# Cutting the inverse of a head pair's row sums into four pieces on VectorE, in an attention block whose order a planner writes

## The chip, the cores and the metric

The kernel runs on the eight cores of one Trainium2 chip. Each core takes one of the eight sequences of the batch, so no core talks to another, and all run the same program on data of the same size. The metric is the device time of the slowest core in microseconds (us).

A core has five engines that work side by side: TensorE (PE, matrix multiplies; its weight loads are listed as PEld), VectorE (DVE), ScalarE (ACT), GpSimd (POOL) and SyncE (SP, which issues the transfers). Each engine takes its instructions strictly in the order in which the program lists them, and engines wait for each other through semaphores.

## What is computed

One transformer-like layer in float16 on x of 8 x 2048 x 1024:

```
xn  = layernorm(x)                                   # no scale, no shift
q, k, v = xn @ wq.T + bq, xn @ wk.T + bk, xn @ wv.T + bv     # 16 heads of 64
attn = softmax(q k^T / 8 + causal mask)              # row sums in float32
s   = (attn @ v) @ wo.T + bo
g   = silu(xn @ weight.T + pooled(xn) @ disha)       # one folded matrix, Weff
out = x + s * g
```

The softmax is not normalised before it multiplies v. The kernel accumulates exp(scores) times v and, with a matrix of ones, the row sums of exp(scores); afterwards the product is multiplied by the inverse of the sums. That inverse is what the change is about.

## The kernel before, in words

The 2048 positions are cut into four chunks of 512 queries (tc = 0 to 3), the 16 heads into eight pairs. A pair of a chunk has a running number k = 8 tc + p, so pairs 8 to 15 belong to chunk 1, 16 to 23 to chunk 2, 24 to 31 to chunk 3. For each pair TensorE multiplies keys by queries (S, line 733) for two key blocks of 128 at a time, ScalarE takes the exponential (E, line 929), GpSimd masks the blocks on the diagonal (line 956), and TensorE accumulates the products with v and the row sums (PV, lines 753, 761 and 766) into the two banks of PSO. Since ScalarE's exponentials set a pace of their own, TensorE fills the time between with "fill" tiles of 32 matmuls (line 721): the projections K, Q, V, the gate G = silu(...), and the output projection O. Fill tiles alternate between the two banks of PSF: tile n + 2 may start only when tile n has been evicted. VectorE evicts the K tiles (line 823), Q (829), V (813) and O (843); ScalarE evicts G (916).

When the last PV of a pair is done, VectorE inverts its row sums. For pairs 8 to 31 this goes in pieces: NRA turns the sums into 16 columns (transpose, line 870); NRB swaps and adds the two halves (two copies, lines 876 and 877, an addition, 879), takes the reciprocal of 16 columns (881) and turns the result back to 512 columns (transpose, 883, into Rb); NRM multiplies PSO by it (893) and writes the normalised product to QA. The first PV of the next pair waits for NRM, since it overwrites PSO.

The order of all instructions on all engines is written by a planner, `schedule()`, which steps a clock of its own and gives each idle engine the next piece of work by fixed costs. On VectorE (`vector()`) a ready eviction goes ahead of anything else; then come the pieces of the inverse; then layer norm, the second half of the O evictions (OM, lines 860 and 864), and the sums that form Weff. A piece that has been started is not interrupted. The order that comes out is fixed when the program is built; on the chip every engine follows it and only the waits vary.

Five times (`GATES`, after pairs 13, 15, 18, 23 and 25) six or eight G tiles are done in one burst, so that ScalarE changes its table only once for them. In the last chunk GpSimd also prepares the residuals of the last output tiles (XB, lines 969 and 971), between two of its masks.

Of the kernel before, what the change touches and what calls it, by code (L numbers as in the profile page):

```python
# [59 lines left out]
TURNED = (1, 2, 3)  # L60
# [15 lines left out]
def schedule():  # L76
# [3 lines left out]
    order, tiles = [], []  # L80
# [11 lines left out]
    def there(what, after=0.0):  # L92
        return done.get(what, NEVER) + after <= clock[0]

    def take(engine, us, what, *token):
        free[engine] = clock[0] + us
        done[what] = clock[0] + us
        if token:
            order.append(token)
# [18 lines left out]
    def o_index(tt, h):  # L118
        return 2 * tt + h
# [165 lines left out]
    def vector():  # L285
        if evictions and tiles[evictions[0]][0] != "G" and there(("tile", evictions[0]), 0.27):
            n = evictions[0]
            w = tiles[n]
            ok = w[0] != "T" or w[1] >= 4
            if w[0] == "O":  # L290
                m = o_index(w[1], w[2])
                ok = m < 4 or there(("ST", m - 4))
            if w[:2] == ("Q", 2):
                ok = there(("WEFF", 15))
            if ok:
                evictions.pop(0)
                take("DVE", 0.77 if w[0] in "KQ" else 0.71, ("ev", n), "EV", n, *w)
                done[w] = free["DVE"]
                if w == ("Q", 3, 7):
                    order.append(("XF",))  # L300
                    done["XF",] = clock[0] + 8.0
                if w == ("V", NTT - 1, 1):
                    order.append(("BO",))
                    done["BO",] = clock[0] + 6.0
                if w[0] == "O":
                    rests.append((n, w[1], w[2]))
                return
        if sums and there(("sums", sums[0]), 0.27):
            k = sums[0]
            for us, piece in ((0.78, "NRA"), (1.75, "NRB")) * (k // 8 in TURNED) + ((0.75, "NRM"),):  # L310
                if (piece, k) not in done:
                    if piece != "NRM" or k // 8 in TURNED or there(("LNK", k), 0.1):
                        take("DVE", us, (piece, k), piece, k)
                    break
            if ("NRM", k) in done:
                sums.pop(0)
            if free["DVE"] > clock[0]:
                return
        soon = min([done.get(("tile", n), NEVER) + 0.27 for n in evictions[:1]] +
                   [done.get(("sums" if k // 8 in TURNED else "LNK", k), NEVER) + 0.27 for k in sums[:1]] + [NEVER])  # L320

        def room(us):

            return not clock[0] < soon < clock[0] + 0.6 * us

        for tt in norms[:2]:
            if ("LNS", tt) not in done:
                if there(("XL", tt)) and there(("LNA", tt - 2)) and room(1.7):
                    take("DVE", 1.75, ("LNS", tt), "LNS", tt)
                    return  # L330
            elif tt == norms[0] and there(("LNR", tt), 0.1) and there(("T-", tt - 2), 0.27) and room(0.65):
                take("DVE", 0.65, ("LNA", tt), "LNA", tt)
                norms.pop(0)
                if tt >= 4:
                    turns.append(tt)
                if 4 <= tt + 2 < NTT and tt >= 4:
                    loads.append(tt + 2)
                return
        if rests:
            n, tt, h = rests[0]  # L340
            if there(("XR", tt)) and room(1.55):
                rests.pop(0)
                take("DVE", 1.6, ("OM", n), "OM", n, tt, h)
                stores.append((n, tt, h))
                return
        if weff and there(("WL", weff[0])) and room(0.68):
            i = weff.pop(0)
            take("DVE", 0.7, ("WEFF", i), "WEFF", i)
            if i + 2 < 2 * ECH:
                reloads.append(i + 2)  # L350
# [54 lines left out]
    order += [("PV", len(bs) - 1)]  # L405
    for n in last[2:4]:
        order.append(("MM", n, 0, ECH - 1))
    order += [("NRA", 31), ("NRB", 31), ("NRM", 31)]
    for n in last[:4]:
        order.append(("MM", n, ECH - 1, ECH))  # L410
    for i, n in enumerate(last):
# [7 lines left out]
def build_program():  # L419
# [106 lines left out]
    with ExitStack() as ctx:  # L526
# [28 lines left out]
        def ps(n):  # L555
            b = bank_of(n)
            return PSF[:, b, :] if b < 2 else PSS[:, b - 2, :]
# [8 lines left out]
        def turned(k):  # L566

            return k + 1 - 8

        def out_buffer(m):  # L570
            return esb[m % 4] if m < 24 else elast[m - 24]
# [199 lines left out]
        def vector_program(dve):  # L771

            for t in ORDER:
# [57 lines left out]
                elif t[0] == "EV" and t[2] == "O":  # L831
                    _, n, _, tt, h = t
                    m = nth[n]
                    c = slice(h * 512, (h + 1) * 512)
                    g = XG[:, tt, 4 * h:4 * h + 4, :].rearrange("p a b -> p (a b)")
                    dve.wait_ge(s_tile, n + 1)
                    dve.wait_ge(s_ev["G"], 2 * tt + h + 1)
                    if m < 24:
                        if m == 0:
                            dve.wait_ge(s_bo, 16)  # L840
                        if m >= 4:
                            dve.wait_ge(s_out[m % 4], 16 * (m // 4))
                        dve.tensor_tensor(esb[m % 4][:], ps(n), bob[:, c], ALU.add).then_inc(s_ev["O"], 1)  # L843
                    else:
                        if m == 30:

                            dve.wait_ge(s_addp, 2)
                        t_m = tlast[(m - 24) % 6]
                        dve.tensor_tensor(t_m[:], ps(n), g, ALU.mult).then_inc(s_ev["O"], 1)
                        if m in BY_DVE:  # L850
                            dve.wait_ge(s_ev["O"], m + 1)
                            dve.wait_ge(s_xb, m - 23)
                            dve.tensor_tensor(out_buffer(m)[:], out_buffer(m)[:], t_m[:], ALU.add).then_inc(s_add, 1)
                elif t[0] == "OM":
                    _, n, tt, h = t
                    m = nth[n]
                    c = slice(h * 512, (h + 1) * 512)
                    g = XG[:, tt, 4 * h:4 * h + 4, :].rearrange("p a b -> p (a b)")
                    dve.wait_ge(s_ev["O"], m + 1)
                    dve.tensor_tensor(esb[m % 4][:], esb[m % 4][:], g, ALU.mult).then_inc(s_mul, 1)  # L860
                    dve.wait_ge(s_mul, m + 1)

                    dve.wait_ge(s_x[tt % 2], 16 * (6 + tt // 2 + 1))
                    dve.tensor_tensor(esb[m % 4][:], esb[m % 4][:], xin[tt % 2][:, c], ALU.add).then_inc(s_add, 1)  # L864
                elif t[0] == "NRA":

                    k = t[1]
                    tc, p = k // 8, k % 8
                    dve.wait_ge(s_pv, sum(8 * (4 * c + 4) for c in range(tc)) + (p + 1) * (4 * tc + 4))
                    dve.transpose(tS[:], PSO[:, 1, :]).then_inc(s_turn, 1)  # L870
                elif t[0] == "NRB":
                    k = t[1]
                    dve.wait_ge(s_turn, turned(k))

                    some = tS[:].rearrange("p (a b) -> p a b", b=32)[:, :, 0]
                    dve.tensor_copy(xS[0:64, :], some[64:128])  # L876
                    dve.tensor_copy(xS[64:128, :], some[0:64]).then_inc(s_inv, 1)  # L877
                    dve.wait_ge(s_inv, 3 * turned(k) - 2)
                    dve.tensor_tensor(xS[:], xS[:], some, ALU.add).then_inc(s_inv, 1)  # L879
                    dve.wait_ge(s_inv, 3 * turned(k) - 1)  # L880
                    dve.reciprocal(rS[:], xS[:]).then_inc(s_inv, 1)  # L881
                    dve.wait_ge(s_inv, 3 * turned(k))
                    dve.transpose(Rb[:], spread).then_inc(s_rb, 1)
                elif t[0] == "NRM":
                    k = t[1]
                    tc, p = k // 8, k % 8
                    if tc in TURNED:
                        R = Rb
                        dve.wait_ge(s_rb, turned(k))
                    else:  # L890
                        R = Rs[k % 2]
                        dve.wait_ge(s_lnk, k + 1)
                    dve.tensor_tensor(QA[tc][:, p, :], PSO[:, 0, :], R[:], ALU.mult).then_inc(s_nrm, 1)
# [134 lines left out]
```

## Time and profile before

| | before |
|---|---|
| median of 3 runs | 527.8 us (527.01, 527.8, 546.92) |
| profiled execution, time | 527.26 us |
| its span, first to last instruction, slowest core (core 4) | 525.7 us |
| spans of the eight cores | 521.0 to 525.7 us |
| busy on core 4: PE, ACT, DVE, POOL | 94%, 66%, 46%, 22% |
| chain of work that ended last | PE 84%, issue 5%, ACT 4%, DVE 4%, DMA 2% |

The third run, 546.92 us, was a disturbed one and is not compared with the others. The profiled execution is of the undisturbed kind; everything below is read from its core 4.

TensorE is nearly always busy, VectorE less than half the time. The chain of work that ended last is followed back from the last instruction, at each step to whatever released it; its share of VectorE is the time in which TensorE, or something that TensorE needed, waited for a VectorE instruction.

### The profile page before, as it was taken

How to read it: one execution, taken by the hardware profiler on the slowest of the kernel's cores; microseconds unless marked ns; L12 is line 12 of the kernel's file. 1: busy time of each engine (PE TensorE's matmuls, PEld its weight loads, DVE VectorE, ACT ScalarE, POOL GpSimd, SP SyncE). 2: the span in 40 equal slices, each digit the busy share in tenths (PEclk: the TensorE clock that was granted, in tenths of full speed). 3: DMA queues.
4: the chain of work that ended last, by engine and by line, in shares of the span. 5: the costliest groups of instructions: out<-in, count | busy, mean ns of one | idle time of the engine just before them, and what ended most of it. 6: DMA issues, size and time to landing. Idle time of an engine off the chain costs nothing.

```text
span 525.7 us, 19908 instructions; the slowest of 8 cores (521.0 to 525.7 us)
## 1 busy us (share of the span) xinstructions
PE 493.1 (94%) x7816; PEld 228.1 (43%) x7816; DVE 243.9 (46%) x435; ACT 349.5 (66%) x415; POOL 117.7 (22%) x157
## 2 busy tenths in 40 slices
PE   4799999999999899999899998999997899999996
PEld 4344444443454454436344434444453344443453
DVE  5256375587631513453033333024400756866655
ACT  3256557777746748884788885687639788787840
POOL 0033342322301202210022221020200522551325
PEclk9999999999999899999899999999999999999999
DMA  7957564266221110530001132011204123233224
GB/s 219 280 138 154 123 178 127 89 128 170 84 82 33 50 42 2 129 75 4 17 27 41 43 93 71 2 42 43 79 19 166 47 99 108 75 123 102 70 74 162
DMA packets 29913, 47.49 MB, mean 90 GB/s; under 512 B 14976, under 2 KB 14976, under 8 KB 29440
## 3 DMA queue, kind: packets, MB, share of 16 engines
q1 hardware_dynamic: 29824, 46.22, 30.2%
q8 instruction: 67, 1.10, 0.9%
q14 instruction: 22, 0.18, 0.1%
HBM read 34.67 MB, written 8.39 MB: 82 GB/s over the span
## 4 chain that ended last, share of the span: by engine, by line
PE 84%; issue 5%; ACT 4%; DVE 4%; DMA 2%; SPq 0%; DVEq 0%; ACTq 0%
PE PSF L721 50%; PE PSS L733 15%; PE PSO L753 13%; PE PSO L766 5%; ACT PT L929 4%; DMA wv_sb<-wv 2%; DVE tS L870 1%; PE PSO L761 1%; PE PSS L721 1%; DVE xS L877 0%; DVE xS L879 0%; DVE xS L876 0%; DVE rS L881 0%; DVE KT L823 0%; ACT L911 0%
## 5 line engine op out<-in xcount | busy, mean ns | idle before, releaser
L929 ACT ACTIVATE PT<-PSS,neg 128x1024 f16<-128x1024 f32 (+1 forms) x320 | 297.9, 983 | 91.9 <-PE PSS L733 91.4
L956 POOL TENSOR_TENSOR PT<-PT,tri_sb 128x256 f16<-128x256 f16 x128 | 90.4, 717 | 390.1 <-ACT PT L929 386.6
L721 PE MATMUL PSF<-XG,wqk 128*32 128x512 f16 x2048 | 131.6, 382 | 0.4 <-issue 0.4
L733 PE MATMUL PSS<-QA,KT 64*128 64x512 f16 (+3 forms) x640 | 101.1, 353 | 10.9 <-ACT PT L929 9.6
L753 PE MATMUL PSO<-PT,Vp 128*32 128x512 f16 (+3 forms) x1280 | 91.4, 355 | 1.4 <-issue 0.5
L721 PEld LDWEIGHTS PSF<-XG,wqk 128*32 128x32 f16 x2048 | 55.6, 97 | 48.9 <-issue 10.6
L733 PEld LDWEIGHTS PSS<-QA,KT 64*128 64x128 f16 x640 | 30.6, 93 | 99.5 <-issue 95.9
L721 PE MATMUL PSF<-wv_sb,XG 128*32 128x512 f16 x1024 | 68.6, 385 | 3.6 <-issue 2.6
L721 PE MATMUL PSF<-wo_sb,QA 128*32 128x512 f16 x896 | 57.8, 380 | 2.6 <-DVE esb L843 1.8
L721 PE MATMUL PSF<-Weff,XG 128*32 128x512 f16 x1024 | 56.7, 379 | 2.3 <-DVE KT L823 1.5
L813 DVE TENSOR_TENSOR Vp<-PSF,bvb 128x512 f16<-128x512 f32 x32 | 21.9, 684 | 75.9 <-PE PSF L721 75.9
L753 PEld LDWEIGHTS PSO<-PT,Vp 128*32 128x32 f16 x1280 | 35.4, 95 | 45.8 <-issue 30.5
L766 PE MATMUL PSO<-PT,ones 128*32 128x512 f16 (+3 forms) x576 | 54.7, 356 | 0.0
L916 ACT ACTIVATE XG<-PSF 128x512 f16<-128x512 f32 x32 | 19.1, 597 | 46.4 <-PE PSF L721 46.4
L829 DVE TENSOR_SCALAR QA<-PSF,bqk 128x512 f16<-128x512 f32 x32 | 23.8, 743 | 54.1 <-PE PSF L721 54.1
L823 DVE TENSOR_SCALAR KT<-PSF,bqk 128x512 f16<-128x512 f32 x32 | 23.7, 740 | 46.2 <-PE PSF L721 46.2
L721 PEld LDWEIGHTS PSF<-Weff,XG 128*32 128x32 f16 x1024 | 31.2, 97 | 27.2 <-issue 4.6
L721 PEld LDWEIGHTS PSF<-wv_sb,XG 128*32 128x32 f16 x1024 | 28.6, 97 | 28.6 <-issue 9.1
L721 PEld LDWEIGHTS PSF<-wo_sb,QA 128*32 128x32 f16 x896 | 23.7, 96 | 25.4 <-issue 7.5
L870 DVE STREAM_TRANSPOSE tS<-PSO 128x512 f32<-128x512 f32 x24 | 17.1, 714 | 36.3 <-PE PSO L766 36.3
L843 DVE TENSOR_TENSOR esb<-PSF,bob 128x512 f32<-128x512 f32 x24 | 16.3, 680 | 32.8 <-PE PSF L721 32.8
L864 DVE TENSOR_TENSOR esb<-esb,xin 128x512 f32<-128x512 f32 x24 | 18.7, 780 | 4.1 <-DVE esb L860 4.1
(53 smaller groups left out, 249.1 us busy)
## 6 DMA issues: line engine op xcount, KB each, us to landing
wqk<-wqk SPq DMA_DIRECT2D x32, 512.0 KB, 3.6
xin<-x SPq DMA_DIRECT2D x24, 256.0 KB, 3.4
out<-esb SPq DMA_DIRECT2D x24, 256.0 KB, 2.3
wbuf<-wT SPq DMA_DIRECT2D x16, 256.0 KB, 3.8
wv_sb<-wv SPq DMA_DIRECT2D x2, 1024.0 KB, 12.2
wo_sb<-wo SPq DMA_DIRECT2D x1, 2048.0 KB, 9.1
out<-elast SPq DMA_DIRECT2D x8, 256.0 KB, 2.3
xfirst<-x SPq DMA_DIRECT2D x2, 512.0 KB, 5.5
```

Source lines behind the costliest of these rows:

```text
L721: ins = pe.matmul(ps(n)[c:c + 32, :], l[:, c:c + 32], r, start=ec == 0, stop=ec == ECH - 1)
L733: ins = pe.matmul(PSS[:, 2 * i + h, off:512], KT[64 * h:64 * h + 64, p, sc * NP:(sc + 1) * NP], QA[tc][64 * h:64 * h + 64, p, off:512], st ...
L753: pe.matmul(PSO[32 * j:32 * j + 32, 0, off:512], Vp[:, sc, p, c:c + 32], PT[u % 8][:, j % 2, off:512], start=sc == 0, stop=sc == 4 * tc + 3)
L766: ins = pe.matmul(PSO[32 * j:32 * j + 32, 1, off:512], ones[:], PT[u % 8][:, j % 2, off:512], start=begin, stop=end)
L813: dve.tensor_tensor(Vp[:, tt, 4 * h:4 * h + 4, :].rearrange("p a b -> p (a b)"), ps(n), bvb[:, h * 512:(h + 1) * 512], ALU.add).then_inc(s ...
L823: dve.tensor_scalar(KT[:, p, tc * 512:(tc + 1) * 512], ps(n), bqk[:, p:p + 1], None, ALU.add).then_inc(s_ev["K"], 1)
L829: dve.tensor_scalar(QA[tc][:, p, :], ps(n), bqk[:, 8 + p:9 + p], None, ALU.add).then_inc(s_ev["Q"], 1)
L864: dve.tensor_tensor(esb[m % 4][:], esb[m % 4][:], xin[tt % 2][:, c], ALU.add).then_inc(s_add, 1)
L870: dve.transpose(tS[:], PSO[:, 1, :]).then_inc(s_turn, 1)
L916: act.activation(g, ps(n), AF.Silu).then_inc(s_ev["G"], 1)
L929: act.activation(PT[u % 8][:, :, off:512], PSS[:, 2 * t[2]:2 * t[2] + 2, off:512], AF.Exp, bias=neg2[:], scale=0.125).then_inc(s_exp, 1)
L956: pool.tensor_tensor(a, a, tri2, ALU.mult).then_inc(s_mask, 1)
```

## The change

NRB is cut in two. The new NRB ends with the reciprocal; the transpose that turns it back becomes a piece of its own, NRC. In the planner NRB's cost goes from 1.75 to 0.98, and NRC costs 0.78; the sum stays what it was but for 0.01. The instructions, their number and the semaphores are the same. What is new is a point at which the planner may put an eviction, after the reciprocal and ahead of the turn back.

```diff
         if sums and there(("sums", sums[0]), 0.27):
             k = sums[0]
-            for us, piece in ((0.78, "NRA"), (1.75, "NRB")) * (k // 8 in TURNED) + ((0.75, "NRM"),):
+            for us, piece in ((0.78, "NRA"), (0.98, "NRB"), (0.78, "NRC")) * (k // 8 in TURNED) + ((0.75, "NRM"),):
                 if (piece, k) not in done:
...
-    order += [("NRA", 31), ("NRB", 31), ("NRM", 31)]
+    order += [("NRA", 31), ("NRB", 31), ("NRC", 31), ("NRM", 31)]
...
                     dve.wait_ge(s_inv, 3 * turned(k) - 1)
                     dve.reciprocal(rS[:], xS[:]).then_inc(s_inv, 1)
+                elif t[0] == "NRC":
+                    k = t[1]
                     dve.wait_ge(s_inv, 3 * turned(k))
                     dve.transpose(Rb[:], spread).then_inc(s_rb, 1)
```

In the new order an eviction stands between reciprocal and turn back at 14 of the 24 pairs: 8, 9, 11, 12, 13, 18, 19, 21 to 26 and 30. At each of the 14 the same eviction stood between the turn back and NRM before. Since the planner steps on from there with other times, the order of TensorE's rows changes too, around pairs 9 to 13 and 28 to 31; the order of ScalarE, of GpSimd and of the transfer queue does not. Two lines were added to the program, so lines above 881 are numbered two higher in the rows of the change (883 becomes 885, 893 becomes 895).

The first place is VectorE at pair 13, just ahead of the first burst of G tiles. Before:

```order
L870 STREAM_TRANSPOSE tS<-PSO 128x512
L876 COPY xS<-tS 64x16
L877 COPY xS<-tS 64x16
L879 TENSOR_TENSOR xS<-xS,tS 128x16
L881 RECIPROCAL rS<-xS 128x16
L883 STREAM_TRANSPOSE Rb<-rS 128x512
L823 TENSOR_SCALAR KT<-PSF,bqk 128x512
L829 TENSOR_SCALAR QA_48<-PSF,bqk 128x512
L893 TENSOR_TENSOR QA_48<-PSO,Rb 128x512
```

The change:

```order
L870 STREAM_TRANSPOSE tS<-PSO 128x512
L876 COPY xS<-tS 64x16
L877 COPY xS<-tS 64x16
L879 TENSOR_TENSOR xS<-xS,tS 128x16
L881 RECIPROCAL rS<-xS 128x16
L823 TENSOR_SCALAR KT<-PSF,bqk 128x512
L885 STREAM_TRANSPOSE Rb<-rS 128x512
L829 TENSOR_SCALAR QA_48<-PSF,bqk 128x512
L895 TENSOR_TENSOR QA_48<-PSO,Rb 128x512
```

The eviction of the K tile (823) has moved ahead of the turn back by one instruction; everything else stands as it did.

The second place is TensorE a little earlier, between pairs 11 and 12, where the eviction of pair 11 came ahead in the same way. Before (S is line 733; the fill tile from wv_sb is a V tile):

```order
L721 MATMUL PSF<-XG,wqk_59 32x512 x24
L733 MATMUL PSS<-QA_48,KT 128x512 x2
L733 MATMUL PSS<-QA_48,KT 128x384 x2
L721 MATMUL PSF<-wv_sb,XG 32x512 x20
L753 MATMUL PSO<-PT_61,Vp 32x512 x4
```

The change:

```order
L721 MATMUL PSF<-XG,wqk_59 32x512 x24
L721 MATMUL PSF<-wv_sb,XG 32x512 x8
L733 MATMUL PSS<-QA_48,KT 128x512 x2
L733 MATMUL PSS<-QA_48,KT 128x384 x2
L721 MATMUL PSF<-wv_sb,XG 32x512 x24
L753 MATMUL PSO<-PT_61,Vp 32x512 x4
```

Eight matmuls of the V tile now go ahead of the two halves of S, and four more ahead of the PV that follows.

The third place is VectorE at pair 29, in the last chunk, where the planner now finds the eviction of an O tile ready one piece sooner still. Before:

```order
L870 STREAM_TRANSPOSE tS<-PSO 128x512
L876 COPY xS<-tS 64x16
L877 COPY xS<-tS 64x16
L879 TENSOR_TENSOR xS<-xS,tS 128x16
L881 RECIPROCAL rS<-xS 128x16
L883 STREAM_TRANSPOSE Rb<-rS 128x512
L843 TENSOR_TENSOR esb_57<-PSF,bob 128x512
L893 TENSOR_TENSOR QA_53<-PSO,Rb 128x512
L843 TENSOR_TENSOR esb_54<-PSF,bob 128x512
```

The change:

```order
L870 STREAM_TRANSPOSE tS<-PSO 128x512
L843 TENSOR_TENSOR esb_57<-PSF,bob 128x512
L876 COPY xS<-tS 64x16
L877 COPY xS<-tS 64x16
L879 TENSOR_TENSOR xS<-xS,tS 128x16
L881 RECIPROCAL rS<-xS 128x16
L885 STREAM_TRANSPOSE Rb<-rS 128x512
L843 TENSOR_TENSOR esb_54<-PSF,bob 128x512
L895 TENSOR_TENSOR QA_53<-PSO,Rb 128x512
```

One eviction (esb_57) has moved from behind the turn back to ahead of the copies, and the next one (esb_54) from behind the multiplication to ahead of it.

## Rows read from the trace of the kernel before

**Rows 1.** Part 1 of the page: busy us, share of the span, instructions.

```profile
PE 493.1 (94%) x7816; PEld 228.1 (43%) x7816; DVE 243.9 (46%) x435; ACT 349.5 (66%) x415; POOL 117.7 (22%) x157
```

**Rows 2.** Waits of PE: engine, line waited for, us in total, times, longest.

```profile
PE PSS L733 <- ACT PT L929: 9.6, 21, 1.3
```

**Rows 3.** Groups by line: busy us, mean ns of one | idle before.

```profile
L883 DVE STREAM_TRANSPOSE Rb<-rS 128x512 f32<-128x512 f32 x24 | 17.1, 711 | 2.5
```

**Rows 4.** Timeline at pair 13: start us, us, instruction [idle before <-releaser].

```profile
147.66 3.07 PE L721 MATMUL PSF<-XG,wqk 128*32 128x512 f16 x52
...
149.61 0.25 DVE L881 RECIPROCAL rS<-xS 128x16 f32<-128x16 f32 x1
...
150.60 0.71 DVE L823 TENSOR_SCALAR KT<-PSF,bqk 128x512 f16<-128x512 f32 x1
...
151.57 1.69 PE L721 MATMUL PSF<-Weff,XG 128*32 128x512 f16 x28 [0.84 <-DVE KT L823]
```

**Rows 5.** Timeline at pair 18.

```profile
237.21 1.56 PE L721 MATMUL PSF<-wv_sb,XG 128*32 128x512 f16 x24
...
240.14 0.65 DVE L813 TENSOR_TENSOR Vp<-PSF,bvb 128x512 f16<-128x512 f32 x1
...
241.05 1.26 PE L721 MATMUL PSF<-Weff,XG 128*32 128x512 f16 x20 [0.56 <-DVE Vp L813]
```

**Rows 6.** Timeline at pair 23.

```profile
321.16 3.23 PE L721 MATMUL PSF<-XG,wqk 128*32 128x512 f16 x56
...
324.05 0.71 DVE L823 TENSOR_SCALAR KT<-PSF,bqk 128x512 f16<-128x512 f32 x1
...
325.01 1.26 PE L721 MATMUL PSF<-Weff,XG 128*32 128x512 f16 x20 [0.61 <-DVE KT L823]
```

**Rows 7.** Timeline at pair 11.

```profile
129.93 0.71 DVE L823 TENSOR_SCALAR KT<-PSF,bqk 128x512 f16<-128x512 f32 x1
...
131.30 0.34 PE L733 MATMUL PSS<-QA,KT 64*128 64x384 f16 x2 [0.44 <-ACT PT L929]
```

**Rows 8.** Timeline at pair 26.

```profile
412.84 1.10 DVE L877 COPY xS<-tS 64x16 f32<-64x16 f32 x1
...
415.32 0.65 DVE L843 TENSOR_TENSOR esb<-PSF,bob 128x512 f32<-128x512 f32 x1
415.90 0.68 DVE L893 TENSOR_TENSOR QA<-PSO,Rb 128x512 f16<-128x512 f32 x1
416.34 0.83 PE L721 MATMUL PSF<-wo_sb,QA 128*32 128x512 f16 x12 [1.26 <-DVE esb L843]
...
416.99 0.62 PE L753 MATMUL PSO<-PT,Vp 128*32 128x512 f16 x8
```

**Rows 9.** Timeline at pair 29.

```profile
470.81 1.20 POOL L971 TENSOR_TENSOR elast<-elast,xlast 128x512 f32<-128x512 f32 x1
471.08 0.97 DVE L879 TENSOR_TENSOR xS<-xS,tS 128x16 f32<-128x16 f32 x1
...
473.73 0.67 DVE L893 TENSOR_TENSOR QA<-PSO,Rb 128x512 f16<-128x512 f32 x1
474.17 1.05 PE L721 MATMUL PSF<-wo_sb,QA 128*32 128x512 f16 x16 [0.58 <-DVE esb L843]
...
475.03 0.62 PE L753 MATMUL PSO<-PT,Vp 128*32 128x512 f16 x8
```

**Rows 10.** Timeline at pair 8.

```profile
102.99 0.71 DVE L829 TENSOR_SCALAR QA<-PSF,bqk 128x512 f16<-128x512 f32 x1
...
103.62 0.68 DVE L893 TENSOR_TENSOR QA<-PSO,Rb 128x512 f16<-128x512 f32 x1
...
105.31 0.60 PE L753 MATMUL PSO<-PT,Vp 128*32 128x512 f16 x8
```

**Rows 11.** The cores: span and mean granted TensorE clock.

```profile
core 3: 521.0 us, clock 1.000
core 4: 525.7 us, clock 0.990
```

## The prediction, on record before the changed kernel ran

> **What bounds the kernel.** I read the busy times first. TensorE is busy 493.1 of 525.7 us [rows 1, 11], so it idles 32.6 us in all, and the number of its matmuls does not change. No rearrangement on VectorE can be worth more than the part of these 32.6 us that VectorE causes. So the next view was the list of TensorE's waits. Its largest entry inside the work is S waiting for ScalarE's exponentials, 9.6 us in 21 waits [rows 2]; VectorE is behind few. I looked each of those up in the timeline, and five remain that stand beside an inversion: pairs 13, 18, 23, 26 and 29, with 0.84, 0.56, 0.61, 1.26 and 0.58 us [rows 4, 5, 6, 8, 9], 3.85 us together. In each the reader is to see the same thing: a fill tile starts 0.25 to 0.4 us after an eviction ends, the row names that eviction as what it waited for, and the eviction had no idle time before it, that is, it had been queued behind the inversion.
>
> **What the change costs.** No instruction is added or taken away. The turn back is the same 24 transposes of 711 ns [rows 3]. What changes is which of two neighbours on VectorE goes first: the eviction gains the length of the turn back, the turn back loses the length of the eviction. The normalising multiplication (NRM) follows both and ends when it did, so long as the evicted tile is there in time. No transfer and no instruction of ScalarE, GpSimd or the transfer queue changes its place.
>
> **The three bursts.** At pair 13 the reciprocal ends at 149.61 + 0.25 = 149.86 and the K eviction starts at 150.60 [rows 4]; it would now start at 149.86, 0.74 us sooner. Its tile is there: of the 52 matmuls from 147.66 the last 32 belong to the Q tile, so the K tile's 20 are through by about 147.66 + 3.07 x 20/52 = 148.8. TensorE stood idle for 0.84 us until 151.57; it would go on at 150.83. Gain 0.74. At pairs 18 and 23 the same distance of 0.74 is more than the whole wait, 0.56 and 0.61 [rows 5, 6]. The tiles are ready there too: the V tile ends at 237.21 + 1.56 = 238.77, 1.4 us before its eviction, and at pair 23 the last 32 of the 56 matmuls belong to the tile after, so the K tile ends near 321.16 + 3.23 x 24/56 = 322.5. Gain 0.56 + 0.61. Behind each lies a burst of six G tiles on TensorE alone, in which no PV waits for NRM, so nothing takes the gain back on the spot. Sum **1.91 us**.
>
> **Pair 11.** The order of TensorE changes: eight V matmuls go ahead of S, made possible by an earlier K eviction. Before, TensorE idled 0.44 us between the halves of S, for an exponential [rows 7]. Eight matmuls are two groups of four; by pair 13's 52 in 3.07 us they take 3.07 x 8/52 = 0.47 us, and would fill that hole. The eviction, now 129.93 - 0.74 = 129.19 to 129.90, is through in time. Gain **0.40 us**, between 0 and 0.44.
>
> **Pair 26.** The eviction moves from 415.32 to about 414.58, so the tile that started at 416.34 could start at 415.60, and the wait of 1.26 falls to 0.52. But PV of pair 27 comes 0.65 us behind that start (416.99), and it waits for NRM, which ends at 415.90 + 0.68 = 416.58 as before [rows 8]. With the 0.26 us that pass at pair 13 between the end of the eviction (151.31) and TensorE's start [rows 4], PV cannot start before 416.84. Of 0.74 us there remain **0.15 us**. The ends are 0 and 0.74.
>
> **Pair 29.** Here the eviction goes ahead of the copies, 2 us earlier than before, and the wait of 0.58 goes. In exchange the whole inversion starts one eviction later, about 0.65 us [rows 8], and this falls into GpSimd's work on the residuals. The addition of line 879 took 0.97 us instead of the 0.18 usual for it, and ended at 472.05, when GpSimd's operation ended at 472.01; at pair 26 a copy took 1.10 [rows 8, 9]. VectorE's small operations wait there for GpSimd's whole operation. Starting the copies 0.65 later makes two copies meet such an operation, and NRM end near 475.9 instead of 473.73 + 0.67 = 474.40. PV of pair 30 started at 475.03; it would start near 476.1. In the meantime TensorE does the four groups (16 matmuls, 1.05 us) of fill and the S that stood behind PV before, so most of it is not lost. I take a gain of **0.35 us**. The ends are 0.58, if nothing meets GpSimd, and a loss of 0.6, if the addition is held too (about 1 us more, as in the row of before).
>
> The Trainium skill, "SBUF — State Buffer", section "Who interferes with whom", says that VectorE and GpSimd share one port pair as an exclusive lock: a VectorE copy in a two-port mode, or an operation with two SBUF inputs, is held for a whole GpSimd instruction, and the order of issue decides who waits. The two held rows agree with it. Taken alone it would price pair 29 at its worse end, 0.95 us under my value, and the sum at 1.86 us; the turn back itself, which goes from SBUF to SBUF, shows no sign of it, its mean over 24 being 711 ns.
>
> **Pair 8 and the rest.** Where the tile is not there by the end of the reciprocal, VectorE now waits with the turn back behind it. At pair 8 the Q eviction started at 102.99. If it can't start sooner, the turn back follows it and NRM ends about 0.7 us after 103.62 + 0.68 = 104.30, at 105.0; with 0.26 it still reaches PV's 105.31 [rows 10]. Cost 0, at most 0.2. The remaining moved evictions end no wait of TensorE that the list shows: 0. The remaining rows of TensorE that change places do the same matmuls; I allow 0.4 either way, the size of the hole at pair 11.
>
> **Sum.** 1.91 + 0.40 + 0.15 + 0.35 = 2.81 us. The profiled execution took 527.26 us in all (span 525.7), between the runs of 527.01 and 527.8, and 0.54 under the median of 527.8. 527.26 - 2.8 gives **524.5 us**. Best ends: 1.91 + 0.44 + 0.74 + 0.58 + 0.4 = 4.07, or 523.2. Worst ends: 1.91 + 0 + 0 - 0.6 - 0.2 - 0.4 = 0.71, or 526.5. The runs' own spread adds 0.3 to each: 522.9 to 526.8.
>
> **Rivals.**
>
> *ScalarE takes it back.* S already waits 9.6 us for ScalarE [rows 2], so TensorE running ahead would wait longer there. Then only a small part shows, about 527.0 us. Against it: ScalarE is busy 66% [rows 1], and the 1.91 us come in front of bursts, in which ScalarE's exponentials have run out, so they come forward as well. It holds for pairs 26 and 29 at most. Chance 0.15.
>
> *The turn back comes late, and the next pair pays.* The place is the last chunk, pairs 26, 28, 29 and 30, where GpSimd's residuals run during the inversion. If the new phase makes the addition wait too, at each of them, NRM ends 0.97 - 0.18 = 0.8 us later. PV has 0.41 us left behind NRM at pair 26 (416.58 to 416.99) and 0.63 at pair 29 (474.40 to 475.03) [rows 8, 9], of which 0.26 is the handing over; so each loses up to 0.65, and the gains of pairs 11, 26 and 29 go. 4 x 0.65 = 2.6 against 1.91: 0.7 us slower, 528.0 us. It decides the sign when three or more of the four are hit. For it speaks that two of these places are hit already; against it that a place hit already can be spared by the shift. Chance 0.12.
>
> *The clock.* The same program took 521.0 us on core 3 at a granted clock of 1.000 and 525.7 on core 4 at 0.990 [rows 11]: 4.7 us hang on stretches at the lower of the two levels (1.2 instead of 2.4 GHz), and the slowest core sets the time. Less idling on TensorE may spare its slowest core a stretch. A third of the 4.7, 1.6 us, beside the gain: 522.9 us. Against it: the big holes around ScalarE stay. Chance 0.07.
>
> *The change doesn't do what it says.* The evictions are ahead in the order but their tiles come late, so they start when they did. 527.3 us, with the reordered rows for nothing. Against it speak the ends of the tiles at pairs 13, 18 and 23. Chance 0.04.
>
> The forecast keeps 0.62. The range of 522.9 to 527.8 holds nearly all of it, ScalarE's case, the last one, and some of the other two; about 0.17 is left out. A difference of 2%, about what a measurement of this kernel can tell from no change, is 10.5 us. It would take a third of all idle time of TensorE to gain that, and none of the rivals loses it: faster 0.02, same 0.95, slower 0.03, the tails for what I have not thought of.
>
> **What the profile of the changed kernel would show.** At pairs 13, 18 and 23 the fill tile after the K or V eviction starts with 0.1 us of idle time or none; if the old waits stand there, the main term is wrong. The second half of S at pair 11 no longer waits 0.44. At pair 26 the eviction is 0.7 us earlier, but PV starts right behind NRM. At pair 29 the copies take about 1 us, and PV of pair 30 is what waits, for NRM. S waiting for ScalarE stays near 9 us; if it has grown by 2, ScalarE took the gain back. The prediction fails if NRM shows as TensorE's wait at many pairs.

## The result: 2.7 us faster, within the 2% that count as the same

| | before | after |
|---|---|---|
| median of the undisturbed runs | 528.1 us (10 runs, 526.34 to 531.12) | 526.0 us (11 runs, 524.27 to 528.07) |
| median of all 20 runs | 537.52 us | 527.8 us |
| ratio of the undisturbed runs | | 0.9948, 95% interval 0.9927 to 0.9969 |
| profiled execution, its span | 527.26, 525.7 us | 528.07, 526.5 us |

In about half the executions of either kernel the cores of one die or of both ran at a lower mean clock and took some 3% longer or more; those are in the medians of all runs and left out of every comparison below (the others are the undisturbed ones), so that the runs "24–31 only", "three swaps" and "residuals alone" are known by the stretches of their other cores alone, not by a time.

The ratio is worth 2.7 us (1.6 to 3.9). The forecast was 2.8 of 527.26, and "within 2%". The predicted time of 524.5 is 1.5 below the median of the undisturbed runs, and the profiled execution lies outside the range of 522.9 to 527.8. That execution is *longer* than the one of before although the kernel is faster. Part 1 of its page and its cores answer to [rows 1, 11]; its slowest core is core 3:

```profile
PE 494.7 (94%) x7816; PEld 234.5 (45%) x7816; DVE 244.4 (46%) x435; ACT 349.8 (66%) x415; POOL 117.4 (22%) x157
...
core 3: 526.5 us, clock 0.986
...
core 6: 518.6 us, clock 0.997
```

TensorE is *busier* by 1.6 us with the same 7816 matmuls. Most of that is the clock: near the end 56 matmuls of one row took 4.89 us here and 3.23 in the execution of before, at the lower of the two levels for a part of it. The view by windows (window, length; busy us and count of PE, PEld, DVE, ACT, POOL; granted clock, DMA share, GB/s) shows 0.92 in the stretch of that row; before, the stretch from 487.0 to 509.5 shows 1.00. The row of before (core 4), then that of the change and its window:

```profile
506.19 3.23 PE L721 MATMUL PSF<-wo_sb,QA 128*32 128x512 f16 x56
```

```profile
504.93 4.89 PE L721 MATMUL PSF<-wo_sb,QA 128*32 128x512 f16 x56
...
487.60:510.20 22.60, 21.00 (x296) 8.78 (x292) 11.95 (x20) 13.76 (x15) 4.97 (x6) 0.92 0.20 71
```

One such stretch costs 1.66 us, and which core meets how many differs from execution to execution (the one in this row has a cause of its own, see the last pair's fill below). So I compare stretch by stretch: the time from the first transpose of one pair's inversion (line 870) to that of the next, the smallest over the cores of a profiled execution. The sum of them takes in, in the same way, the first eight pairs from about the first exponential on and the end of the program. Between two executions of the same order these smallest values agree mostly within 0.1 us (0.15 from 28 to 29, up to 0.6 from 12 to 13), so a sum is good to about half a us. By them the change is worth 2.62 us.

Now the places of the prediction, in the timeline of core 3. At pair 13, answering [rows 4]:

```profile
148.24 2.86 PE L721 MATMUL PSF<-XG,wqk 128*32 128x512 f16 x48
150.18 0.25 DVE L881 RECIPROCAL rS<-xS 128x16 f32<-128x16 f32 x1
150.35 0.69 DVE L823 TENSOR_SCALAR KT<-PSF,bqk 128x512 f16<-128x512 f32 x1
150.95 0.70 DVE L885 STREAM_TRANSPOSE Rb<-rS 128x512 f32<-128x512 f32 x1
151.35 1.91 PE L721 MATMUL PSF<-Weff,XG 128*32 128x512 f16 x32 [0.26 <-DVE KT L823]
```

The eviction is in front of the turn back and the fill's wait is 0.26 instead of 0.84. At pairs 18 and 23 [rows 5, 6] the waits are gone: in these two rows of pair 18 the second starts ahead of the first one's end:

```profile
238.51 1.99 PE L721 MATMUL PSF<-XG,wqk 128*32 128x512 f16 x32
240.24 6.09 PE L721 MATMUL PSF<-Weff,XG 128*32 128x512 f16 x108
```

and so it is at pair 23:

```profile
320.45 3.24 PE L721 MATMUL PSF<-XG,wqk 128*32 128x512 f16 x56
323.47 8.85 PE L721 MATMUL PSF<-Weff,XG 128*32 128x512 f16 x160
```

At pair 11 [rows 7] the second half of S no longer waits 0.44: both halves are one row, right behind the eight matmuls of the V tile.

```profile
131.28 0.60 PE L721 MATMUL PSF<-wv_sb,XG 128*32 128x512 f16 x8
131.81 0.72 PE L733 MATMUL PSS<-QA,KT 64*128 64x512 f16 x4
```

At pair 26, answering [rows 8]:

```profile
410.94 1.16 POOL L971 TENSOR_TENSOR elast<-bob,XG 128x512 f32<-128x512 f16 x1
411.03 1.10 DVE L877 COPY xS<-tS 64x16 f32<-64x16 f32 x1
412.69 0.69 DVE L843 TENSOR_TENSOR esb<-PSF,bob 128x512 f32<-128x512 f32 x1
413.78 0.83 PE L721 MATMUL PSF<-wo_sb,QA 128*32 128x512 f16 x12 [0.51 <-DVE esb L843]
414.10 0.69 DVE L895 TENSOR_TENSOR QA<-PSO,Rb 128x512 f16<-128x512 f32 x1
414.94 0.63 PE L753 MATMUL PSO<-PT,Vp 128*32 128x512 f16 x8 [0.33 <-DVE QA L895]
```

The fill's wait has fallen from 1.26 to 0.51, and now PV waits 0.33 for NRM, right behind it. At pair 29, answering [rows 9]:

```profile
469.09 0.65 DVE L843 TENSOR_TENSOR esb<-PSF,bob 128x512 f32<-128x512 f32 x1
469.78 0.42 DVE L876 COPY xS<-tS 64x16 f32<-64x16 f32 x1
470.12 1.17 POOL L971 TENSOR_TENSOR elast<-bob,XG 128x512 f32<-128x512 f16 x1
470.21 1.10 DVE L877 COPY xS<-tS 64x16 f32<-64x16 f32 x1
471.42 0.18 DVE L879 TENSOR_TENSOR xS<-xS,tS 128x16 f32<-128x16 f32 x1
471.43 1.20 POOL L973 TENSOR_TENSOR elast<-elast,xlast 128x512 f32<-128x512 f32 x1
...
473.28 0.67 DVE L895 TENSOR_TENSOR QA<-PSO,Rb 128x512 f16<-128x512 f32 x1
474.24 0.63 PE L753 MATMUL PSO<-PT,Vp 128*32 128x512 f16 x8
```

Both copies are held by GpSimd's operations (0.42 and 1.10 instead of 0.17), and the addition is not. PV of pair 30 does not wait for NRM, as the prediction had expected of it: NRM is through at 473.95 and PV starts at 474.24, with no idle time before it. TensorE's waits for the exponentials, answering [rows 2], are 9.0 us in 18 instead of 9.6 in 21:

```profile
PE PSS L733 <- ACT PT L931: 9.0, 18, 1.3
PE PSO L753 <- POOL PT L958: 1.1, 3, 0.6
```

### The profile page after: what moved, and what is told of

Its sections match the earlier page's. It is cut to its first block, busy times and chain, and to the rows that moved or that the text cites. A ratio compares the mean times of both kernels' runs of the same rounds, so it can differ in the third digit from the quotient of the medians.

```text
span 526.5 us, 19908 instructions; the slowest of 8 cores (518.6 to 526.5 us)
## 1 busy us (share of the span) xinstructions
PE 494.7 (94%) x7816; PEld 234.5 (45%) x7816; DVE 244.4 (46%) x435; ACT 349.8 (66%) x415; POOL 117.4 (22%) x157
## 4 chain that ended last, share of the span: by engine, by line
PE 86%; issue 4%; ACT 4%; DVE 3%; DMA 2%; POOL 1%; SPq 0%; DVEq 0%; ACTq 0%; POOLq 0%
PE PSF L721 52%; PE PSS L733 15%; PE PSO L753 13%; PE PSO L766 5%; ACT PT L931 3%; DMA wv_sb<-wv 2%; PE PSO L761 1%; PE PSS L721 1%; POOL PT L958 1%; DVE tS L870 0%; DVE Rb L885 0%; DVE QA L895 0%; DVE xS L877 0%; DVE xS L879 0%; ACT L913 0%
## 5 line engine op out<-in xcount | busy, mean ns | idle before, releaser
L721 PE MATMUL PSF<-wo_sb,QA 128*32 128x512 f16 x896 | 59.0, 389 | 1.9 <-issue 0.8
L721 PEld LDWEIGHTS PSF<-Weff,XG 128*32 128x32 f16 x1024 | 37.6, 97 | 18.4 <-issue 1.7
```

The costliest lines, as they stand in the source:

```text
L721: ins = pe.matmul(ps(n)[c:c + 32, :], l[:, c:c + 32], r, start=ec == 0, stop=ec == ECH - 1)
```

## The experiments

The table holds every run's difference to before, by stretch (us; pairs from and to). "Rest" is all stretches not listed.

| stretch | before | after | 8–23 only | 24–31 only | three swaps | 14 swaps | fill back | residuals alone | change + residuals | 8–23 + residuals | all three | all four |
|---|---|---|---|---|---|---|---|---|---|---|---|---|
| 8–14 | 72.26 | −1.31 | −1.27 | +0.08 | −0.91 | −0.90 | −1.58 | 0.00 | −1.55 | −1.21 | −1.25 | −1.38 |
| 18–19 | 28.28 | −0.73 | −0.74 | 0.00 | −0.74 | −0.73 | −0.73 | 0.00 | −0.73 | −0.72 | −0.73 | −0.73 |
| 23–24 | 34.02 | −0.79 | −0.79 | −0.01 | −0.79 | −0.79 | −0.79 | +0.01 | −0.79 | −0.79 | −0.79 | −0.79 |
| 25–26 | 34.85 | −0.28 | +0.01 | −0.28 | 0.00 | −0.26 | −0.26 | +0.01 | −0.26 | 0.00 | −0.27 | −0.26 |
| 26–27 | 20.39 | −0.22 | +0.04 | −0.22 | +0.04 | −0.22 | −0.22 | −1.44 | −1.44 | −1.44 | −1.44 | −1.44 |
| 27–28 | 19.18 | −0.10 | +0.01 | −0.24 | 0.00 | 0.00 | −0.09 | 0.00 | −0.10 | 0.00 | −0.10 | −0.10 |
| 28–29 | 18.99 | +0.62 | 0.00 | +0.61 | +0.01 | 0.00 | +0.62 | +0.14 | +0.29 | 0.00 | +0.30 | +0.07 |
| 29–30 | 19.84 | −0.70 | 0.00 | −0.69 | 0.00 | 0.00 | −0.69 | −0.75 | −0.69 | −0.76 | −0.69 | −0.82 |
| 30–31 | 20.04 | +0.78 | +0.11 | +0.79 | +0.11 | +0.11 | +0.09 | 0.00 | +0.31 | 0.00 | −0.35 | −0.35 |
| rest | | +0.11 | +0.16 | −0.09 | +0.22 | +0.28 | +0.24 | +0.13 | +0.13 | +0.11 | +0.16 | +0.23 |
| sum | 493.27 | −2.62 | −2.48 | −0.03 | −2.06 | −2.51 | −3.40 | −1.89 | −4.82 | −4.79 | −5.16 | −5.57 |

**Four pieces for one part of the pairs.** For pairs 8 to 23 only; the complement has `k >= 24`.

```diff
+            cut = k < 24
+            inverse = ((0.78, "NRA"), (0.98, "NRB"), (0.78, "NRC")) if cut else ((0.78, "NRA"), (1.75, "NRB"))
...
+                        if piece == "NRB" and not cut:
+                            order.append(("NRC", k))
```

> The inverse is cut into four pieces for pairs 8 to 23 alone; from pair 24 on reciprocal and turn back stay one piece, and the planner's order of the last chunk is that of the kernel before. Theory (TensorE's waits for evictions at pairs 11, 13, 18 and 23 are the whole gain, and the reordered last chunk gives about 1 us of it back): the time from the inversion of pair 8 to that of pair 25 shrinks by 2.7 us as it did with the full change, the rest stays as before within 0.3 us; about 0.5 to 0.6% under the kernel before, 0.1 to 0.2% better than the full change. Rival (the last chunk loses nothing, the core shown was only at a lower clock): as the full change or 0.5 us worse, since pairs 25 to 27 lose their gain of 0.5 to 0.6 us.

> The complement: four pieces for pairs 24 to 31 alone, with the order of the last chunk that the full change has; pairs 8 to 23 as before. Theory: pairs 8 to 25 take what they took before within 0.2 us, pairs 25 to 28 gain 0.5 to 0.6 us, pairs 28 to 31 lose 0.7 to 0.9 us; in all 0 to 0.5 us slower than the kernel before. Rival (the whole change gains in all parts): 0.5 us or more faster.

Nearly the whole change, 2.48 of 2.62, is in pairs 8 to 23 (runs of 524.81, 524.92 and 526.04 beside one of before, 527.25). Four pieces from pair 24 on gain 0.74 up to pair 28 and give back 0.71 after it: a draw of two parts, 0.03 faster, where 0 to 0.5 slower was expected.

**The eviction alone, at three places and at 14.** The order of before, in which only the eviction is moved ahead of the turn back, so TensorE's order stays.

The list of pairs is (13, 18, 23), or the 14.

```diff
+            cut = False
...
+    for k in (13, 18, 23):
+        c = order.index(("NRC", k))
+        j = next(i for i in range(c + 1, len(order)) if order[i][0] == "EV" and order[i][2] in "KQVO")
...
+        order.insert(c, order.pop(j))
```

> The order of the kernel before on every engine, but at pairs 13, 18 and 23 the one eviction behind the turn back is put ahead of it. Nothing else moves, TensorE's order is that of before. Theory (the eviction alone): TensorE's waits of 0.84, 0.56 and 0.61 us ahead of the bursts go, each of these stretches is shorter by 0.55 to 0.85 us, in all 2.0 to 2.4 us; all other stretches as before within 0.1 us. Rival (the gain comes from TensorE's new order): under 0.5 us in all.

> TensorE's order of before and, at all 14 pairs, the one eviction put ahead of the turn back; no replanning. Theory: pairs 13, 18 and 23 gain 0.9, 0.7 and 0.8 us, 25 and 26 0.25 us each, pair 11 nothing (its gain needs TensorE's new order), and pairs 28 to 31 lose nothing, since their loss came with the new order; in all 2.7 to 3.1 us less. Rival (the loss at pairs 28 to 31 is the eviction at pair 30 ahead of the turn back): 28 to 31 lose 0.5 us or more here too, in all 2.2 us or less.

Three moved instructions are worth 2.06 of 2.62 us, with all else in its old place; 2.0 to 2.4 were expected. The 14 come to 2.51, less than the 2.7 to 3.1 expected and more than the rival's 2.2. With all 14, pair 26 has the same −0.22 as the change, but 28 to 31 lose only 0.11 in place of 0.70. So the loss of the last chunk comes from what else the planner reordered, not from an eviction ahead of the turn back. Pair 11 gained nothing in either: its stretch (11 to 12) is 0.50 shorter in every run with the new order of TensorE, and unchanged in these two.

**GpSimd's residuals behind the turn back.** Seven of the eight residuals of the last chunk wait until the turn back of a pair is through, so that they no longer fall into an inversion. Run on the change (twice), on the cut for pairs 8 to 23, and on the kernel before alone.

```diff
+                    if m != 26:
+                        pool.wait_ge(s_rb, turned({24: 26, 25: 26, 27: 28, 28: 28, 29: 29, 30: 29, 31: 30}[m]))
```

> The full change, and in the last chunk GpSimd waits with its residual products until the inverse of the pair they fall into has been turned back (seven of the eight). Theory of the port (VectorE's copies and additions wait for GpSimd's whole operation): the copies of 0.42 to 1.10 us and the additions of 0.97 us at pairs 26, 28, 29 and 30 all take 0.17 to 0.19 us, the inversions there end 0.8 to 1.7 us sooner; if the loss of the last chunk came from them, pairs 28 to 31 come back to the kernel before, 0.8 us or more faster than the full change. Rival (the loss comes from the order of the fill tiles): the operations are short again, but the last chunk takes what it took with the full change within 0.4 us, since TensorE does not wait for the normalisation there.

> The full change with GpSimd's residuals held until the turn back, once more, for its time: the stretches of the first look add up to 4.8 us under the kernel before and 2.1 us under the full change, so 0.9% under before. If the change of clock level between executions hides it, no difference to the full change's 0.5% can be told.

> Four pieces for pairs 8 to 23 alone, the last chunk in the order of before, and GpSimd's residuals held until the turn back. Theory (evictions in chunks 1 and 2, the port in chunk 3): pairs 8 to 25 as with the full change, 2.7 us less; the waits of 1.26 us at pair 26 and 0.58 at pair 29 go with the held copies, 1.6 to 1.9 us; pairs 28 to 29 and 30 to 31 as before within 0.2; in all 4.3 to 4.7 us less than the kernel before. Rival (the split is needed in the last chunk too): 25 to 31 gains under 1 us.

> The kernel before with its order untouched, reciprocal and turn back one piece everywhere; only GpSimd's residuals wait until the turn back, as in the two runs with that wait. Theory (the port's part and the split's part add): pairs 8 to 25 as before within 0.1 us, 26 to 27 shorter by 1.4, 29 to 30 by 0.7 to 0.8, in all 2.1 us less than before; the split's 2.7 us in pairs 8 to 25 come on top of it. Rival (the split made the room for it): 1 us or less.

The copies are short again. Pair 26 in the timeline of core 0 (cut for 8 to 23, with the later residuals):

```profile
404.67 0.17 DVE L880 COPY xS<-tS 64x16 f32<-64x16 f32 x1
404.86 0.17 DVE L881 COPY xS<-tS 64x16 f32<-64x16 f32 x1
...
406.70 1.16 POOL L977 TENSOR_TENSOR elast<-bob,XG 128x512 f32<-128x512 f16 x1 [3.54 <-DVE Rb L889]
...
408.66 1.05 DVE L864 TENSOR_TENSOR esb<-esb,XG 128x512 f32<-128x512 f32 x1
```

GpSimd waited 3.54 us for the turn back, and what it holds now is a part of OM (1.05 instead of 0.69), which none of TensorE's waits names. This alone is worth 1.89 us (2.1 were expected) and adds to the change; with the cut for 8 to 23 it comes to 4.79, a little over the 4.3 to 4.7 expected. On the change, 28 to 31 come back to what they took before (−0.09), as the theory of the port had it. But the same wait on the kernel before gains 0.61 there by itself, so it makes up for the loss and does not show where the loss comes from. The timed ratios are 0.9928 (0.9899 to 0.9957) on the change and 0.9918 (0.9886 to 0.995) on the cut for 8 to 23, with runs of 522.71 to 523.69 and 521.45 to 523.44. The first execution of the change with it gave −4.77 by stretches, beside −4.82.

**The last pair's fill, put back.** In the new order the last three fill groups stand ahead of S in pair 31; here they stand behind the PV where they were before, and the eviction that follows them moves with them. Alone, and with the later residuals ("all three").

> The full change, and in the last pair the three groups of fill that the new order puts ahead of S of its third but last step stand behind it again, as before the change. Theory (the new order has used up its fill, so TensorE waits for ScalarE and the masks at the end of pair 31, and S comes too late): the last pair gets 0.4 to 0.7 us shorter than with the full change, its waits for exponentials and masks there shrink from 1.3 to under 0.8 us. Rival (the fill only stands elsewhere): within 0.2 us.

> The full change, the residuals held until the turn back, and the three groups of fill of the last pair put back. Theory: the parts add: pairs 8 to 25 2.8 us less than before, 25 to 28 1.8 less, 28 to 31 0.3 to 0.6 less; 5.0 us or 0.95% less than the kernel before. Rival (with the residuals out of the way the last pair no longer lacks fill): 4.8 us, as without putting it back.

The loss from 30 to 31 goes from 0.78 to 0.09. The waits in 24 us at the end of the last pair show why. Before (core 4, 489 to 513), after (core 3, 487 to 511), then with the fill back (core 7, 481.5 to 505):

```profile
PE PSS L733 <- ACT PT L929: 0.2, 1, 0.2
```

```profile
PE PSS L733 <- ACT PT L931: 0.8, 2, 0.5
PE PSO L753 <- POOL PT L958: 0.6, 1, 0.6
```

```profile
PE PSS L744 <- ACT PT L942: 0.6, 1, 0.6
PE PSO L764 <- POOL PT L969: 0.3, 1, 0.3
```

Before, the second is not in the list. With the fill back the two fall from 1.4 to 0.9, not quite to the 0.8 expected: fill that is done early is missing where TensorE has nothing to do but wait for ScalarE and the masks. "All three" has two runs to compare, 522.28 and 523.14, beside 528.33 to 530.24.

The smallest values leave out a second cost of this order. In the four profiled executions that have it (the change, 24–31 only, and the change with the later residuals, twice) 7 of the 32 cores take 1.6 to 1.7 us more than the rest from 30 to 31, at a granted clock of 0.92 over that stretch, where core 0 of the change shows 1.00. In the nine executions with the fill in its old place or put back, none of the 72 cores does. The core that sets the time of the change's profiled execution is one of the seven. TensorE's waits just ahead of it are the same on cores that kept the higher clock (0.5 for ScalarE and 0.57 for the mask on cores 0, 2 and 3), so what decides which core falls is not shown.

**What was left of 28 to 29.** In the change the timeline of this stretch has three waits that before did not have (core 3):

```profile
452.77 0.65 DVE L843 TENSOR_TENSOR esb<-PSF,bob 128x512 f32<-128x512 f32 x1
...
453.94 0.40 PE L721 MATMUL PSF<-wo_sb,QA 128*32 128x512 f16 x4 [0.33 <-issue]
...
464.84 1.05 PE L721 MATMUL PSF<-wo_sb,QA 128*32 128x512 f16 x16 [0.17 <-issue]
...
465.45 0.69 DVE L860 TENSOR_TENSOR esb<-esb,XG 128x512 f32<-128x512 f32 x1
...
465.60 2.15 POOL L958 TENSOR_TENSOR PT<-PT,tri_sb 128x256 f16<-128x256 f16 x2 [0.49 <-ACT PT L931]
...
468.00 0.24 PE L753 MATMUL PSO<-PT,Vp 128*32 128x128 f16 x4 [0.33 <-POOL PT L958]
```

First, since one fill group more was done ahead of it, the last group before S is the first of a new tile, and its bank is the one whose eviction stands behind the turn back. (The row says only "issue", so the eviction is inferred; with the later residuals, where it is 1.2 us earlier, this wait is gone, and so is the second one, of 0.17.) Last, OM's first operation starts 0.15 us ahead of GpSimd's last two masks, and these take 2.15 us; before, OM came 0.62 behind their start and they took 1.84 (core 4):

```profile
467.26 1.84 POOL L956 TENSOR_TENSOR PT<-PT,tri_sb 128x256 f16<-128x256 f16 x2 [0.19 <-ACT PT L929]
...
467.88 0.69 DVE L860 TENSOR_TENSOR esb<-esb,XG 128x512 f32<-128x512 f32 x1
```

PV waits for the mask. To test this, VectorE waits for the third mask of pair 29 before that OM:

```diff
+    LATE = [t for t in ORDER[:ORDER.index(("NRA", 29))] if t[0] == "OM"][-1]
...
+                    if t == LATE:
+                        dve.wait_ge(s_mask, 119)
```

> All three parts as before, and one more: ahead of the last multiplication and addition of the O evictions' second half before the sums of pair 29 are turned, VectorE waits for the third of pair 29's four masks (as it happened to stand in the kernel before). Theory: of the 0.62 us that pair 28 to 29 lost, one half was the fill group that waits for the eviction behind the turn back (0.17 to 0.33), which the later residuals removed already, and the other half is GpSimd, whose last two masks took 2.15 instead of 1.84 because VectorE's operation with two SBUF inputs started 0.15 ahead of them; PV waits 0.24 to 0.33 for the last mask. Then the two masks take 1.84 again, PV's wait for the last mask goes, and 28 to 29 comes from 0.30 above before to between -0.1 and +0.05; the sum of the stretches from -5.16 to about -5.45. Rival: the order of the fill groups behind it is the cause; 28 to 29 stays at +0.30 and the sum at -5.2. Second rival: the later addition takes it back, the transpose of pair 29 stands right behind it; 28 to 29 falls by 0.3 and 29 to 30 grows by 0.2 or more.

In the timeline of core 1 the masks take 1.29 for two (1.84 were expected), and it is VectorE that waits, 1.09 us:

```profile
461.39 1.29 POOL L972 TENSOR_TENSOR PT<-PT,tri_sb 128x256 f16<-128x256 f16 x2 [0.34 <-ACT PT L945]
462.23 1.00 DVE L874 TENSOR_TENSOR esb<-esb,XG 128x512 f32<-128x512 f32 x1 [1.09 <-POOL PT L972]
463.23 0.38 PE L765 MATMUL PSO<-PT,Vp 128*32 128x256 f16 x8
```

PV does not wait, and 28 to 29 falls from +0.30 to +0.07, just above the +0.05 that the theory allowed; 29 to 30 did not grow, so the second rival falls with the first. This kernel, "all four", has the shortest times of all: 519.21 to 521.62 beside 526.21 to 529.24, ratio 0.9871 (0.9843 to 0.99).

## Why the prediction was right in its sum and wrong in its time

That the sum of 2.81 came so near the 2.62 measured is in part luck. The terms of the bursts and of pairs 11, 25 and 26 were together 0.9 us too small, the last chunk's 1.05 too large, and the two nearly cancel. Two steps failed: the planner's new order in the last chunk, priced at nothing, and the 0.3 us for the spread of the runs, on which the time rests.

- **The bursts, 1.91 predicted, about 2.4 measured.** The mechanism is shown by the run that moves only these three evictions. What was mis-sized is the price of a wait. At pairs 18 and 23 I took the idle time in brackets, 0.56 and 0.61, as the most that could be won, and the stretches fell by 0.73 and 0.79. That idle time counts from the modelled end of the last matmul; where nothing waits, the next row starts 0.26 ahead of that end (238.51 + 1.99 = 240.50 against 240.24 at pair 18). Removing a wait gives its idle time and this overlap, 0.82 at pair 18 (2.55 us from start to start before, from the row below to 241.05, and 1.73 after), of which 0.73 reached the next pair.

```profile
238.50 1.99 PE L721 MATMUL PSF<-XG,wqk 128*32 128x512 f16 x32
```

- **Pair 11, 0.40 predicted, 0.50 measured**, and through the new order of TensorE, as the prediction had it.
- **Pair 26, 0.15 predicted, 0.22 measured.** PV stands right behind NRM, so the other 0.5 of the fill's wait was worth nothing. The 14 swaps and the cut from 24 on show the same 0.22.
- **Pair 25, taken as 0, gave 0.28.** The same overlap hides a short wait: before, the V eviction ended at 380.06 (row below), and with 0.26 the next G tile could start at 380.32, while the one ahead of it was done by 378.26 + 1.73 = 379.99. A wait of 0.33 behind matmuls shows little or no idle time, and the list had none here.

```profile
378.26 6.33 PE L721 MATMUL PSF<-Weff,XG 128*32 128x512 f16 x107
379.41 0.65 DVE L813 TENSOR_TENSOR Vp<-PSF,bvb 128x512 f16<-128x512 f32 x1
```

- **Pair 29 and the rest of the last chunk, a gain of 0.35 predicted, a loss of 0.70 measured from 28 to 31: the first step that failed.** The copies were held as forecast, and 29 to 30 even gained 0.70, more than the best end of 0.58. The loss, 0.62 and 0.78, stands at either side of it, and I had priced the planner's new order there at nothing ("the remaining rows of TensorE that change places do the same matmuls; I allow 0.4 either way"). It is three things: a fill group that, by the rows, now needs an eviction queued behind the turn back; masks held by an OM that came earlier; and a last pair that has used up its fill. The last two were each taken away by an edit of their own; the first went together with the later residuals, which move other things too, so it is argued from the rows. The Trainium skill, "SBUF — State Buffer", section "Who interferes with whom", says that the order of issue decides whether VectorE or GpSimd waits on their shared port; the masks bear this out in both directions (2.15 us with OM 0.15 ahead of them, 1.29 with VectorE made to wait).
- **Pair 8, 0 predicted.** It measured +0.22, with one fill group more (4 matmuls, 0.22 us) in that stretch, which is missing in another: 0.
- **The time itself, 524.5 predicted: the second step that failed.** The working stood on one execution of 527.26, 0.9 under the median of its kernel, and let the runs' spread add 0.3. The runs compared here spread over 4.8 us before and 3.8 after, and a stretch at the lower clock on the slowest core is worth 1.66; the profiled execution of the change had one in its last pair, where the new order brings it on. A range that starts from one execution needs about 2 us on either side for the spread alone (half of the 3.8 to 4.8).
- **The rivals.** "ScalarE takes it back" holds for pair 31 alone. "The turn back comes late" was seen at pair 29, where both copies were held, yet 29 to 30 gained 0.70; it is not what the last chunk lost by. The clock went the other way than the rival had it: in the last pair the change adds a stretch at the lower level on some cores, and that made the profiled execution of the faster kernel the longer one.

Two ends of the working, 0.58 and −0.6 at pair 29, bounded the one row I had looked at; the new order around it needed a bound of its own.

## What to carry to other kernels

Price a wait from start to start of the waiting engine's rows, not by the idle time shown, and bound it by how much sooner its releaser comes. When a planner is given a new point to choose at, what it does at that point and what it reshuffles afterwards are two edits: run the first without the second. Where two engines hold each other, let the one wait whose result nobody needs soon; here one semaphore wait on GpSimd, put on the kernel before, gained 1.89 us, beside 2.62 for the change.

## What the runs showed of the hardware

- An instruction that needs nothing of the one before it on VectorE starts ahead of that one's end: the eviction at 150.35 with the reciprocal from 150.18 to 150.43. At pairs 11 and 26 it is the same (130.00 with the reciprocal from 129.84 to 130.09; 412.69 with 412.52 to 412.77). The turn back, which needs the reciprocal, started 0.10 us after its end in the kernel before (149.86, then the row below). The eviction at pair 13 so came 0.82 sooner, not 0.74.

```profile
149.96 0.71 DVE L883 STREAM_TRANSPOSE Rb<-rS 128x512 f32<-128x512 f32 x1
```

- In the rows here the hold between VectorE and GpSimd lasts to the end of the operation that came first, and in one case 0.01 us decided: the copy from 411.03 ended at 412.13, GpSimd's operation at 412.10; the addition that started at 471.42, ahead of GpSimd's 471.43, took its usual 0.18.
